# Self-attention of the last two layers: projections as three fp32r passes, and TensorE jobs of a step gathered by data type

### What does this kernel compute?

```python
def _attention(xq, xkv, wq, wk, wv, wo, bo):
    q = (xq @ wq).reshape(B, S, N_HEADS, D_HEAD)
    k = (xkv @ wk).reshape(B, T, N_HEADS, D_HEAD)
    v = (xkv @ wv).reshape(B, T, N_HEADS, D_HEAD)
    attn = jnp.einsum('bihd,bjhd->bhij', q, k) * scale
    attn = jax.nn.softmax(attn, axis=-1)
    out = jnp.einsum('bhij,bjhd->bihd', attn, v).reshape(B, S, D_ATTN)
    return out @ wo + bo
h = _layernorm(x, ln1_g, ln1_b)
x = _attention(h, h, sa_wq, sa_wk, sa_wv, sa_wo, sa_bo) + x
h = _layernorm(x, ln2_g, ln2_b)
x = _attention(h, cond_emb, ca_wq, ca_wk, ca_wv, ca_wo, ca_bo) + x
h = _layernorm(x, ln3_g, ln3_b)
...
```

### Which lines change?

- QK and V of layers 2 and 3 become three fp32r passes: rounded weights times rounded h, the weights' rest times rounded h, rounded weights times h's rest. QK so has 6 passes of 512 columns; V is done for two pairs of heads at once, 256 columns wide, in two halves, one half in each step.
- Their operands are split ahead: the norm's output on ACT and DVE (as it was for the cross-attention already), the weights by a new job WS on ACT and POOL, four per layer.
- The order of a step on PE becomes: SC0, QK, SC1, M0 (fp32r) | PV0, O, PV1 (fp32) | SC2, V, M1, SC3, M2, M3 (fp32r) | DEN, PV2, PV3, T (fp32). The wait of SC0 for the maxima moves to its fourth pass.
- Each of the steps 6 to 13 carries one KV and one G; before, each of the steps 10 to 13 carried two and two.
- Tiles move (w_hi lies where pts lies, wa goes into the arena, vbz has another layout), V's copy and PV follow the new layout of v2.

```diff
@@ -128,44 +128,46 @@
             for job in beside.get(place, ()):
                 put(*job)
 
-        put("SC", layer, s, 0)
-        if s >= 2:
-            put("O", layer, s - 2)
         if s:
             put("TAKE", layer, s - 1)
-        extra("start")
+        put("SC", layer, s, 0)
+        if nxt:
+            put("QK", layer, s + 1)
+            put("HI", layer, s + 1)
+        put("SC", layer, s, 1)
         if nxt:
             put("LO", layer, s + 1)
             put("M", layer, s + 1, 0)
+        put("PV", layer, s, 0)
+        if s >= 2:
+            put("O", layer, s - 2)
+        extra("start")
+        put("PV", layer, s, 1)
         extra("gap0")
-        put("SC", layer, s, 1)
-        put("PV", layer, s, 0)
-        if nxt:
-            put("M", layer, s + 1, 1)
-        extra("gap1")
         if s:
             put("DSUM", layer, s - 1)
         put("SC", layer, s, 2)
-        put("PV", layer, s, 1)
+        if s % 2:
+            if nxt:
+                put("V", layer, s + 1, 1)
+        elif s + 2 < STEPS:
+            put("V", layer, s + 2, 0)
         if nxt:
-            put("V", layer, s + 1)
+            put("M", layer, s + 1, 1)
+        put("SC", layer, s, 3)
+        if nxt:
             put("M", layer, s + 1, 2)
-        extra("gap2")
-        put("SC", layer, s, 3)
+            put("M", layer, s + 1, 3)
+        extra("gap1")
         if s:
             put("DEN", layer, s - 1)
         put("PV", layer, s, 2)
-        if nxt:
-            put("M", layer, s + 1, 3)
-        if s + 2 < STEPS:
-            put("QK", layer, s + 2)
-        if nxt:
-            put("T", layer, s + 1)
-        if s + 2 < STEPS:
-            put("HI", layer, s + 2)
+        extra("gap2")
         if s:
             put("ON", layer, s - 1)
         put("PV", layer, s, 3)
+        if nxt:
+            put("T", layer, s + 1)
 
     def cross_step(layer, k):
         if k < UNITS:
...
@@ -905,6 +927,12 @@
                 pool.tensor_tensor(mine, mine, rows[:, ROWV[name], :].unsqueeze(1).to_broadcast([P, QT, D]),
                                    ALU.add).then_inc(row_added, 1)
 
+            def split_weights(layer, i):
+
+                mine = slice(2 * i * P, 2 * (i + 1) * P)
+                pool.wait_ge(w_rounded, deep.count("WS", layer, i))
+                pool.tensor_tensor(wa_lo[:, :, mine], wa[:, 0:3, mine], w_hi[:, i].bitcast(F32), ALU.subtract).then_inc(w_split, 1)
+
             def scale_pair(layer, s):
                 n = pair_no(layer, s)
                 pool.wait_ge(den_done, n + 1)
...
@@ -961,21 +991,35 @@
             def project_qk(it, layer, s):
                 b, p = divmod(s, PAIRS)
                 if s == 0:
-                    pe.wait_ge(wa_loaded, 64 * (layer - LAYERS[0] + 1))
                     pe.wait_ge(deep_ready, DEEP_READY)
+                if b == 0 and p % 2 == 0:
+                    pe.wait_ge(w_split, deep.count("WS", layer, p // 2))
                 if p == 0:
                     taken(deep.item("LNT", layer, 1, b))
+                w, tokens = open_item(it), slice(b * T, (b + 1) * T)
+                for n in range(3):
+                    if p == 0 and n == 2:
+                        pe.wait_ge(h_split, split_norm(layer, 1, b))
+                    for j in range(2):
+                        high, low = w_hi[:, p // 2, j, p % 2 * P:(p % 2 + 1) * P], wa_lo[:, j, p * P:(p + 1) * P]
+                        left, right = ((high, h_hi), (low, h_hi), (high, h_lo))[n]
+                        mm = pe.matmul(w[:, j, :], left, right[:, tokens], start=(n == 0), stop=(n == 2), skip_group_check=True)
+                mm.then_inc(work_full, 1)
+
+            def project_v(it, layer, s, half):
+                b, p = divmod(s, PAIRS)
+                if b == 0 and half == 0:
+                    pe.wait_ge(w_split, deep.count("WS", layer, p // 2))
+                if p == 0 and half == 0:
+                    taken(deep.item("LNT", layer, 1, b))
+                    pe.wait_ge(h_split, split_norm(layer, 1, b))
                 w = open_item(it)
-                for j in range(2):
-                    mm = pe.matmul(w[:, j, :], wa[:, j, p * P:(p + 1) * P], hT[:, b * T:(b + 1) * T], start=True, stop=True)
-                mm.then_inc(work_full, 1)
-
-            def project_v(it, s):
-                b, p = divmod(s, PAIRS)
-                w = open_item(it)
-                for t in range(QT):
-                    mm = pe.matmul(w[:, 0, t * P:(t + 1) * P], hT[:, b * T + t * P:b * T + (t + 1) * P],
-                                   wa[:, 2, p * P:(p + 1) * P], start=True, stop=True)
+                high, low = w_hi[:, p // 2, 2, :], wa_lo[:, 2, p * P:(p + 2) * P]
+                for t in range(2):
+                    tokens = slice(b * T + (2 * half + t) * P, b * T + (2 * half + t + 1) * P)
+                    for n, (left, right) in enumerate(((h_hi, high), (h_hi, low), (h_lo, high))):
+                        mm = pe.matmul(w[:, 0, t * 2 * P:(t + 1) * 2 * P], left[:, tokens], right,
+                                       start=(n == 0), stop=(n == 2), skip_group_check=True)
                 mm.then_inc(work_full, 1)
 
             def largest_self(it, layer, s, t):
...
@@ -998,7 +1042,6 @@
 
             def score_pair(layer, s, u):
                 if u == 0:
-                    taken(deep.item("T", layer, s))
                     taken(deep.item("QK", layer, s))
                 if deep.st_use["SC", layer, s, u]:
                     pe.wait_ge(st2_taken, deep.st_use["SC", layer, s, u])
...
@@ -1006,6 +1049,8 @@
                     pe.wait_ge(work_free[2], deep.st_early)
                 keys = slice(u * P, (u + 1) * P)
                 for n in range(4):
+                    if n == 3 and u == 0:
+                        taken(deep.item("T", layer, s))
                     for h in range(2):
                         r = slice(h * HB, (h + 1) * HB)
                         left, right = ((hi2[r, s % 2, 1, keys], hi2[r, s % 2, 0, :]), (hi2[r, s % 2, 1, keys], lo2[r, s % 2, 0, :]),
...
@@ -1383,9 +1429,16 @@
                 if layer == 0 and norm == 1:
                     act.wait_ge(masks_loaded, 16 * 5)
                 ins = act.activation(hT[:, dst], w[:, 0, :], ACT.Identity, bias=cols[:, c:c + 1], scale=cols[:, g:g + 1])
-                if norm == 2 and layer > 1:
+                if norm < 3 and layer > 1:
                     ins = act.activation(h_hi[:, dst], w[:, 0, :], ACT.Identity, bias=cols[:, c:c + 1], scale=cols[:, g:g + 1])
                 ins.then_inc(work_free[it.slot], 1)
+
+            def round_weights(layer, i):
+
+                act.wait_ge(wa_loaded, 64 * (layer - LAYERS[0] + 1))
+                if layer > LAYERS[0]:
+                    act.wait_ge(out_full, deep.count("XA", layer - 1, 3))
+                act.activation(w_hi[:, i], wa[:, 0:3, 2 * i * P:2 * (i + 1) * P], ACT.Copy).then_inc(w_rounded, 1)
 
             def exp_pair(layer, s, u):
                 n = pair_no(layer, s)
...
@@ -1705,7 +1760,7 @@
                         norm_root(u)
                     elif what == "LZ":
                         norm_apply(layer, u)
-                    elif what == "LNT" and i == 2 and layer > 1:
+                    elif what == "LNT" and i < 3 and layer > 1:
                         dst = slice(u * T, (u + 1) * T)
                         dve.wait_ge(work_free[it.slot], it.free())
                         dve.tensor_tensor(h_lo[:, dst], hT[:, dst], h_hi[:, dst].bitcast(F32), ALU.subtract).then_inc(h_split, 1)
...
```

More of the change, by code:

```diff
@@ L38 @@
 EPS = 1e-5
-ARENA = 134
+ARENA = 150
 LN_NAMES = ["l0n1", "l0n2", "l0n3", "l1n", "l2n1", "l2n2", "l2n3", "l3n1", "l3n2", "l3n3"]
@@ L370, in deep_order @@
         21: {"start": [("F", 1, 0, 0)], "end": [("F", 1, 1, 0)]},
-        22: {"start": [("OUT", 1, 0)], "mid": [("LS", 2, 1, 0)], "end": [("LR", 2, 1, 0)]},
+        22: {"start": [("OUT", 1, 0)], "mid": [("LS", 2, 1, 0)], "end": [("LR", 2, 1, 0), ("WS", 2, 0)]},
         23: {"start": [("LZ", 2, 1, 0)], "mid": [("LNT", 2, 1, 0)]},
@@ L385, in deep_order @@
     put("M", 2, 0, 1)
-    put("V", 2, 0)
+    put("WS", 2, 1)
+    put("V", 2, 0, 0)
+    put("V", 2, 0, 1)
     put("LNT", 1, 3, 1)
@@ L394, in deep_order @@
     for layer in LAYERS:
-        put("QK", layer, 1)
-        put("HI", layer, 1)
         for s in range(STEPS):
@@ L402, in deep_order @@
                 beside = {"start": [("LR", layer, 1, 1)], "gap2": [("LZ", layer, 1, 1)]}
+            if s == 1:
+                beside["gap0"] = [("WS", layer, 2)]
             if s == 3:
-                beside = {"gap2": [("LNT", layer, 1, 1)]}
+                beside = {"gap0": [("WS", layer, 3)], "gap2": [("LNT", layer, 1, 1)]}
+            if 6 <= s < 6 + PAIRS:
+                beside = {"gap0": [("KV", layer, s - 6)], "gap2": [("G", layer, s - 6)]}
             if s == PAIRS + 1:
[L406 to L410, removed]
+                beside["gap0"].insert(0, ("XA", layer, 0))
```

(48 more changed lines are left out.)

### What did one profiled run look like?

One profiled execution on the slowest core, in us unless ns is written; L12 is line 12 of the kernel. 1 busy time (PEld: TensorE's weight loads), 2 busy tenths in 40 slices (PEclk: granted clock), 3 DMA queues, 4 the chain that ended last, 5 costly groups with the idle time before them and its releaser, 6 DMA issues.

```text
span 1068.3 us, 13856 instructions
## 1 busy us (share of the span) xinstructions
PE 925.0 (87%) x5276; PEld 559.6 (52%) x5276; DVE 665.8 (62%) x1204; ACT 464.8 (44%) x629; POOL 372.9 (35%) x264
## 2 busy tenths in 40 slices
PE   5999977778758999999999887689999999998877
PEld 2555643445434455554545686444555544457854
DVE  6777765664762766666555695446666665556953
ACT  5454553445423444444544343134444444443431
POOL 2242210000001565555344432005665544544420
PEclk9899998899877999999999898889999999998989
DMA  5000001003002000000000050000000000000000
GB/s 212 13 19 20 14 7 33 1 9 113 0 1 69 1 1 1 1 1 1 1 1 1 1 149 0 1 1 1 1 1 2 1 1 1 1 1 1 1 1 20
DMA packets 14301, 18.73 MB, mean 18 GB/s; under 512 B 1851, under 2 KB 11164, under 8 KB 14108
## 3 DMA queue, kind: packets, MB, share of 16 engines
q1 hardware_dynamic: 14236, 17.85, 5.5%
HBM read 14.58 MB, written 0.52 MB: 14 GB/s over the span
## 4 chain that ended last, share of the span: by engine, by line
PE 65%; DVE 23%; ACT 5%; issue 5%; POOL 1%; DVEq 0%; POOLq 0%; ACTq 0%
PE st L1013 11%; PE oacc L1029 11%; PE work L970 5%; PE work L987 4%; DVE mneg L1719 3%; PE work L977 3%; PE oacc L1050 3%; PE work L1291 3%; DVE mneg L1664 2%; PE oacc L1268 2%; PE work L1301 2%; PE oacc L1280 2%; DVE peak L1598 2%; PE work L1134 1%; PE work L1240 1%
## 5 line engine op out<-in xcount | busy, mean ns | idle before, releaser
L1719 DVE TENSOR_REDUCE mneg<-work 128x2 f32<-128x1024 f32 x128 | 156.0, 1222 | 99.2 <-PE work L987 98.9
L1395 ACT ACTIVATE probs<-st 128x1024 f32<-128x1024 f32 x128 | 131.1, 1024 | 104.2 <-PE st L1013 104.2
L894 POOL TENSOR_TENSOR psum<-psum,probs 128x1024 f32<-128x1024 f32 x64 | 151.2, 2363 | 67.5 <-ACT probs L1395 64.2
L894 POOL TENSOR_TENSOR psum<-probs 128x1024 f32<-128x1024 f32 x32 | 76.1, 2379 | 202.1 <-ACT probs L1395 202.1
L1029 PE MATMUL oacc<-probs,v 128*64 128x512 f32 x512 | 139.4, 623 | 0.0
L905 POOL TENSOR_TENSOR x_res<-x_res,rows 128x512 f32<-128x512 f32 x20 | 25.8, 1290 | 190.5 <-DVE z L1560 184.2
L1715 DVE TENSOR_TENSOR lo<-work,hi 128x1024 fp32r<-128x1024 f32 x32 | 39.2, 1224 | 72.6 <-ACT hi L1464 72.4
L1664 DVE TENSOR_REDUCE mneg<-work 128x8 f32<-128x616 f32 (+4 forms) x55 | 51.0, 942 | 35.6 <-PE work L1204 21.7
L987 PE MATMUL work<-hi 64*128 64x512 f32 x256 | 64.8, 502 | 6.4 <-DVE lo L1715 4.7
L970 PE MATMUL work<-hT,wa 128*128 128x512 f32 x128 | 64.2, 624 | 1.2 <-DVE rden L1589 0.9
L1453 ACT ACTIVATE probs<-work 77x1024 f32<-77x1024 f32 (+3 forms) x50 | 46.1, 928 | 42.6 <-PE work L1240 42.5
(11 more groups left out here) (226 smaller groups left out, 1917.0 us busy)
## 6 DMA issues: line engine op xcount, KB each, us to landing
kp<-k SPq DMA_DIRECT2D x32, 64.0 KB, 2.0
wa<-wts_in SPq DMA_DIRECT2D x2, 832.0 KB, 6.3
wb<-wts_in SPq DMA_DIRECT2D x1, 1344.0 KB, 11.6
rows<-rows_in SPq DMA_DIRECT2D x1, 896.0 KB, 6.6
w_l3m<-wts_in SPq DMA_DIRECT2D x1, 768.0 KB, 4.3
w_l2m<-wts_in SPq DMA_DIRECT2D x1, 768.0 KB, 4.1
ks<-k SPq DMA_DIRECT2D x32, 19.5 KB, 1.8
x_res<-x_in SPq DMA_DIRECT2D x2, 256.0 KB, 4.1
```

The source lines that it names most:

```text
L894: pool.tensor_tensor(total, one, probs2[:, u], ALU.add).then_inc(pair_added, 1)
L1395: act.activation(probs2[:, u], st[:, :, :], ACT.Exp, scale=HB ** -0.5).then_inc(st2_taken, 1)
L1719: dve.tensor_reduce(mneg[:, u, 0:HB + 1:HB], w[:, :, :], AX.X, ALU.max, negate=True).then_inc(work_free[it.slot], 1)
```

### What were the times without the change?

| what | before |
|---|---|
| median of 3 runs | 1067.7 us (1064.2 to 1068.85) |
| profiled execution, its span | 1070.0 us, 1068.3 us |
| PE, DVE, ACT, POOL busy | 925.0, 665.8, 464.8, 372.9 us |
| 425 to 456 us (plain steps): PE, DVE, ACT, POOL busy | 31.00, 20.57, 14.41, 18.14 of 31 us |
| granted TensorE clock in that stretch | 1.00 |

### What was predicted before the run?

The prediction took gapless PE to bound plain steps before, with hand-over chains making PE wait after the change. It summed +8 (plain steps) - 7 (KV and G spread) + 5 (openings, last steps) = +6, so 1074 us, 8 in 10 within 1048 to 1092.

### Did it help?

The kernel now needs 2.5% more time.

The changed kernel takes 1092.23 us in the median (1091.07 to 1093.55) against 1066.09 us of the kernel before: ratio 1.0248, 95% interval 1.0222 to 1.0273, so 26 us slower. The profiled execution took 1093.55 us (span 1091.8), that of before 1070.0 (1068.3). PE is busy for slightly less, 920.3 against 925.0 us; it waits more.

A forecast was written before the change was run, and what follows sets the result against it.

The forecast's parts named there:

- Each layer's opening (split norm and weights) and its last step: Start and end of each layer, where SC0 meets SC1 with no QK between: about 2 to 3 us added.
- Direction: Whole kernel: waits of some 2 us a step, 0.5 more than saved; chances faster 0.27, same 0.25, slower 0.48.
- The chain from SC2 over the exponential, SC3, M2 and its reduction to DEN: In a step: SC3 starts 2.3 us after SC2's start, M2 at 3.3, DEN, using M2's buffer, at 5.1.
- The plain step at 14.9 us: Steps without KV and G: 14.9 us instead of 14.34, +8 us over 16 plain steps.
- The first half: From SC0: SC0 and QK end at 2.4 us, M0 starts at 3.7; M0, PV0, O and PV1 bring 7.1.
- The second half: From SC2's start: DEN starts at 5.1 us; PV2, PV3 and T bring 7.8.
- PE's own work: In a plain step: QK 1.82 to some 1.4 us, V 1.09 to some 0.7, fewer type changes save about 0.6.
- KV and G spread over eight steps: Lost waits of doubled steps, 4.2 + 1.4 us a layer, and some type changes; with +0.5 each in 16 steps, about -7 us.

### Why the kernel became slower, and where the prediction failed

The main cause is a collision of DVE and POOL in step 1 of each layer. The new order moves the root of a norm, twelve tiny DVE operations, to a place where POOL works through four operations one after another; four of the twelve each last until a POOL operation ends (1.23 to 2.28 us instead of 0.17), the reductions of the maxima behind them come late, and PE stands 9.2 us and then runs at half clock for 6 us. With the root moved to step 0, where POOL rests, the kernel took 1068.1 instead of 1092.2 us, 24 us less; in the two traces 22.5 us of it lie in the first steps of the two layers. With the new order but the old projections, where the root met three POOL operations and not four, the wait was 7.5 us.

The waiting of DVE for POOL agrees with the Trainium skill, "SBUF — State Buffer", section "Who interferes with whom": DVE and GpSimd share a pair of ports as an exclusive lock, contended for when a DVE operation with two SBUF inputs meets a GpSimd one that reads SBUF, or when DVE is in a two-port mode, and then the other waits for the whole instruction. In the rows three of the four long operations end within 0.03 us of a listed end of a POOL operation; they show the waiting, not the ports.

These 24 us are not 24 parts of the 26 that the kernel lost. The loss is a balance: the new projections in the old order made the kernel 10 us faster (1055.9 us), so the order costs 36 us on top of them, and moving the denominators (DEN) behind the last PV of a step gave back 20 us by itself (1072.0 us). The second cost, PE's wait before DEN in every step, had been forecast; the first had not.

Point by point:

- *Each layer's opening (split norm and weights) and its last step were to add 2 to 3 us.* This step failed; it is why the time came out at 1092 and not at the forecast 1074 us. The first steps, from the first SC to DEN of step 2, added 9.8 and 11.1 us, 20.9 us where the sum had 5. With the root moved they took 39.4 and 39.7 us against 41.1 and 39.6 before, so the split norm and the weights by themselves did not lengthen the opening. The forecast followed the jobs of PE, and of DVE and ACT only those on its chain; the side jobs (the norm's root) were taken along with their old duration. That they moved was in the diff, and a long operation of 128x4 that ends with a POOL operation was already in the trace of before: the root's first took 0.89 us there and ended at 355.17, a POOL operation at 355.14.
- *Direction: the order would cost more than the projections save.* Right in kind: the projections alone made the kernel 10 us faster, the order alone 31 us slower. That it came out clearly slower was in part luck, as the collision was not foreseen: without it the kernel took 1.0034 times the time of before (1.0013 to 1.0055), 2 us more where 6 were forecast.
- *The chain from SC2 over the exponential, SC3, M2 and its reduction to DEN.* Right, nearly to the number: it was forecast to hold DEN until 5.1 us after SC2, and in a plain step it came at 5.07. With DEN behind the last PV a plain step fell from 15.14 to 14.33 us.
- *The plain step at 14.9 us.* Measured 15.14. The first half was sized 0.4 us too short: 7.5 us from SC0 to the end of PV1 for the forecast 7.1, of it QK 1.60 instead of 1.4, and SC0's fourth pass held back by the maxima. The second half was 0.2 us shorter than forecast, 7.6 for 7.8.
- *PE's own work was to fall by 1.4 us a step: 0.8 from the projections, 0.6 from two changes of data type instead of five.* Wrong, though hidden behind the chain. In the old order, where PE has no gap, the projections brought 0.5 us (14.33 to 13.80). A job is about 0.1 us longer in front of one that uses the array in another form, and that holds between two fp32r jobs as well: SC's last pass was 0.33 us ahead of V, which uses all 128 rows, and 0.24 ahead of M, which is cut into two halves of 64 rows like SC. The data type alone showed no such price: QK's last two passes took 0.46 us ahead of T (fp32, all 128 rows) in the old order, and 0.56 ahead of SC (fp32r, halves) in the new one. QK and V stand in the fp32r groups with all 128 rows, so the new step has eight changes of form against ten of before: by this count some 0.2 us, an estimate.
- *KV and G spread over eight steps, with the plain steps +8 - 7 us in all, about +0.5 a layer.* Right in kind: their waits left the list. With the root moved, layer 2 from DEN of step 1 to its last DEN was 239.34 us against 236.65 before, +2.7, and layer 3 +2.8; the plain step, 0.8 us longer than before and not 0.5, accounts for much of that.

For the price of a change of form the Trainium skill, "TensorEngine Tiling (Array Packing)", section "Key Properties", says that changing the tiling mode drains TensorE. The rows fit that (0.33 against 0.24 us a pass) but show only the longer time; that page gives no time for it.

What is left open: that the sum of both repairs is kept when they are made together was not tried, nor was the root in step 1 with POOL at rest. With DEN moved no idle time is listed in a plain step, yet it takes 14.33 us, 0.5 more than the old order with the same projections. By the trace M3 still waits there for M1's reduction and M0 for HI, under matmuls shown as busy (M2 and M3 last 0.94 us up to the next job, where a pass takes 0.23); no run tested that.

### What carries over to other kernels?

When a reorder moves a job, look at every engine's work at the new place, also for jobs that are small and off the path: a chain of tiny DVE operations beside a busy POOL waited here once for each of the four POOL operations that it met. Then follow each buffer's hand-over: a job put right behind the two that share its buffers waits for their readers, whatever PE has saved. And when TensorE jobs are grouped, look at the form of the array they use and not at the data type alone; the rows suggest it, no run tried it.

### What did the runs show of the hardware?

- A DVE operation of 128x4 took up to 2.28 us beside a running POOL operation, and 0.16 to 0.17 us when POOL rested; the reductions from PSUM kept their 1.22 us beside POOL.
- Two projections of 512 columns took 1.49 us (old order) or 1.60 us (new order) as three fp32r passes and 1.82 us as fp32 matmuls; V's work of one step took 0.90 against 1.09 us.
- A last fp32r pass took 0.33 us ahead of a job on all 128 rows and 0.24 ahead of one on 64-row halves, itself being on halves.
- After 9.2 us without work TensorE's granted clock was 0.50 (its 1.2 GHz level) for the next 6 us; where that stand was gone it stayed at 1.00.
